# Expert outputs: scatter-add into token rows in place of gathers, with the combination rewritten

**Profile.** How to read it: one execution, slowest core, us unless ns; L and a number is a source line. 1 busy time by engine, 2 the same in 40 slices (tenths; PEclk the granted TensorE clock), 3 DMA queues, 4 the chain that set the end, 5 groups by cost and what they waited for, 6 DMA issues and landing times. The chain is left out here.

```text
span 7468.7 us, 88839 instructions
## 1 busy us (share of the span) xinstructions
PE 5841.8 (78%) x27576; PEld 3998.3 (54%) x27688; DVE 5272.3 (71%) x7003; ACT 3341.5 (45%) x5605; POOL 4175.0 (56%) x2356
## 2 busy tenths in 40 slices
PE   6888888888888788578788887888788887888632
PEld 4566556666655566445555555555555554555411
DVE  4554455445554455469999999999999999999644
ACT  2222222222222222246666666665666666666400
POOL 1111111111111111159999999999999999999776
PEclk8888788778888888788898888988888888988866
DMA  2000000000000000133323233232333323233332
GB/s 87 22 17 14 13 13 13 13 13 12 12 12 13 12 12 12 32 136 101 121 84 122 87 118 119 84 119 79 128 105 99 121 78 124 91 114 109 110 99 75
DMA packets 263153, 512.57 MB, mean 69 GB/s; under 512 B 65868, under 2 KB 150542, under 8 KB 261394
## 3 DMA queue, kind: packets, MB, share of 16 engines
q1 hardware_dynamic: 228882, 488.83, 19.9%
q0 software_dynamic: 25344, 9.45, 0.5%
q10 hardware_dynamic: 8448, 8.39, 0.3%
HBM read 473.24 MB, written 93.13 MB: 76 GB/s over the span
## 5 line engine op out<-in xcount | busy, mean ns | idle before, releaser
L1715 POOL TENSOR_TENSOR m_dBu<-m_u,m_BC 128x1024 f32<-128x1024 f32 x1024 | 2429.1, 2397 | 20.6 <-DVE m_psH L1801 14.1
L1625 ACT ACTIVATE m_psH<-m_dt,m_al 128x512 f32<-128x512 f32 x2048 | 1327.3, 682 | 892.5 <-DVE m_hC L1807 619.0
L1495 PE MATMUL m_psY<-m_ident,m_hC 128*128 128x128 f32 x8192 | 1223.3, 307 | 431.3 <-DVE m_hC L1807 431.3
L1801 DVE TENSOR_TENSOR_SCAN m_psH<-m_psH,m_dBu 128x512 f32<-128x512 f32 x1280 | 1491.6, 1211 | 94.6 <-ACT m_psH L1625 59.2
L1495 PEld LDWEIGHTS m_psY<-m_ident,m_hC 128*128 128x128 f32 x8192 | 1089.2, 160 | 685.4 <-DVE m_hC L1807 546.3
L470 POOL TENSOR_SCALAR sb_rstd<-sb_mv 128x4 f32<-128x4 f32 x33 | 7.6, 231 | 2122.3 <-DVE sb_mv L601 2122.3
L1404 PE MATMUL m_psP<-m_xT,m_wi 128*128 128x512 f32 x2112 | 988.7, 613 | 78.8 <-DMA m_wi<-conv_weights 78.8
L1705 POOL TENSOR_TENSOR m_hC<-m_hh,m_BC 128x1024 f32<-128x1024 f32 x384 | 906.9, 2362 | 193.4 <-DVE m_hh L1801 190.5
L545 ACT ACTIVATE sb_pr<-psS,sb_nmax 128x256 f32<-128x256 f32 (+2 forms) x1280 | 431.6, 422 | 1086.5 <-DVE sb_nmax L658 1034.4
L1801 DVE TENSOR_TENSOR_SCAN m_hh<-m_psH,m_dBu 128x512 f32<-128x512 f32 x768 | 894.4, 1206 | 22.2 <-DVE m_yo L1773 11.9
L1807 DVE TENSOR_TENSOR m_hC<-m_psH,m_BC 128x1024 f32<-128x1024 f32 x640 | 783.9, 1225 | 79.0
(11 more groups left out here) (266 smaller groups left out, 8090.2 us busy)
## 6 DMA issues: line engine op xcount, KB each, us to landing
m_BC<-mixer_inputs SPq DMA_DIRECT2D x264, 1024.0 KB, 7.7
m_wi<-conv_weights SPq DMA_DIRECT2D x134, 512.0 KB, 3.2
sb_xa<-x SPq DMA_DIRECT2D x17, 512.0 KB
m_xT<-xn_feature_major SPq DMA_DIRECT2D x17, 512.0 KB, 4.9
m_wz<-f_win SPq DMA_DIRECT2D x17, 512.0 KB, 4.2
mixed_rows<-m_yo SPq DMA_DIRECT2D x17, 512.0 KB, 9.9
expert_rows<-sb_zero SPq DMA_DIRECT2D x8, 1024.0 KB, 12.9
sb_xr<-x SPq DMA_DIRECT2D x16, 512.0 KB
```

The costliest lines, as they stand in the source:

```text
L1495: ins = t.matmul(psY[:, i * P:(i + 1) * P], hC[:, v % NC, k, i * P:(i + 1) * P], ident[:, :], start=False, stop=(j == SUM_ORDER[-1] and k ...
L1625: ins = a.activation(psH[:, w % 2, k, :], dt[:, m, :], ACT.Exp, scale=al[:, d, m, 2 * j + k:2 * j + k + 1])
L1715: dBu_ok.raised_by(g.tensor_tensor(dBu[:, w % NB, :, :], u[:, m % 2, :].unsqueeze(1).to_broadcast([P, 2, S]), BC[:, j, 0, :, :], ALU.mult))
L1801: ins = v.tensor_tensor_scan(h[:, k, :], psH[:, w % 2, k, :], dBu[:, w % NB, k, :], 0.0, ALU.mult, ALU.add)
```

**Old kernel.**

| what | value |
|---|---|
| time, median of 3 | 7473.56 us (7462.83 to 7487.06) |
| profiled execution, its own time | 7470.43 us |
| its span in the profile | 7468.7 us |
| PE busy over the span | 5841.8 us (78%) |
| VectorE busy | 5272.3 us (71%) |
| GpSimd busy | 4175.0 us (56%) |
| ScalarE busy | 3341.5 us (45%) |
| mean DMA rate | 69 GB/s |

**Computes.**

```python
def experts(x, gate_w, bias, W1, W3, W2, sw1, sw3, sw2):   # E=32, K=4, C=256
    X = x.reshape(-1, D)
    scores = jax.nn.sigmoid(X @ gate_w.T)
    _, idx = jax.lax.top_k(scores + bias[None, :], K)
    w = jnp.take_along_axis(scores, idx, axis=-1)
    w = w / jnp.clip(jnp.sum(w, axis=-1, keepdims=True), 1e-12, None)
    eid = idx.reshape(-1)
    onehot = (eid[:, None] == jnp.arange(E)[None, :]).astype(jnp.int32)
    pos = jnp.take_along_axis(jnp.cumsum(onehot, axis=0) - 1, eid[:, None], axis=1)[:, 0]
    valid, posc = pos < C, jnp.minimum(pos, C - 1)
    xe = zeros((E, C, D)).at[eid, posc].add(where(valid[:, None], repeat(X, K, axis=0), 0))
    h = silu(einsum('ecd,edi->eci', xe, W1)) * einsum('ecd,edi->eci', xe, W3)
    ye = einsum('eci,eid->ecd', h, W2)
    yrows = ye[eid, posc] * where(valid, w.reshape(-1), 0)[:, None]
    out = yrows.reshape(-1, K, D).sum(axis=1)
    return out + silu(X @ sw1.T) * (X @ sw3.T) @ sw2.T

x = x + attention(ln(x)) * silu(ffn(ln(x)))          # layer 0
x = x + mixer(ln(x)) * silu(experts(ln(x)))          # layer 1; mixer: two-way state-space scan
```

**Change tried.** A row in `expert_rows` grows from 256 to 289 values: the token's normalised row, its 32 dense gate weights (zero where the expert was not chosen), and its token number. Unused slots carry a token number out of bounds. An expert's phase loads the row, its own weight column and the token number, multiplies its output by the weight on ScalarE, and GpSimd adds the rows to `expert_sums` in DRAM with two accumulating indirect DMAs, in step 2 of the next phase. `expert_sums` is set to zero during layer 0. The combination reads 512 KB of these sums per sequence in place of the gathers, has three input buffers and doubled working tiles, is unrolled, and interleaves its stages across sequences. The mixer's weight loads are split over two queues, the weaving starts after its own four loads, the first weights come straight from the woven tile in SBUF, and the store to `conv_weights` runs beside the first phase's start.

```diff
+ROW = D + E + 1
...
-                sp.wait_ge(made, 1)
-                sp.dma_start(XE.rearrange("(p n) d -> p n d", p=P)[:, 0:8, :],
-                             zero[:, :].rearrange("p (n d) -> p n d", d=D)).then_inc(zeroed, 16)
-                for k in range(1, E * CAP // P // 8):
-                    sp.dma_start(XE.rearrange("(p n) d -> p n d", p=P)[:, 8 * k:8 * k + 8, :],
-                                 zero[:, :].rearrange("p (n d) -> p n d", d=D)).then_inc(zeroed, 16)
-                sp.wait_ge(zeroed, 16 * (E * CAP // P // 8))
+                sp.wait_ge(made, 2)
+                for k in range(0, E * CAP // P, EMPTY):
+                    n = min(EMPTY, E * CAP // P - k)
+                    sp.dma_start(XE.rearrange("(p n) d -> p n d", p=P)[:, k:k + n, :], empty[:, 0:n, :]).then_inc(zeroed, 16)
+                sp.wait_ge(zeroed, 16 * -(-(E * CAP // P) // EMPTY))
...
-                    sp.wait_ge(slot_ok.sem, slot_ok.value(b, 1))
-                    sp.dma_start(slots_dram[bass.ds(b, 1), :, :].rearrange("a p n -> (a p) n"),
-                                 slot[:, :, :].rearrange("p a b -> p (a b)")).then_inc(stored.sem, 16)
-                    sp.dma_start(gates_dram[bass.ds(b, 1), :, :].rearrange("a p n -> (a p) n"),
-                                 gout[:, :, :].rearrange("p a b -> p (a b)")).then_inc(stored.sem, 16)
+                    sp.dma_start(rows(YT, b), empty[:, 0:NBLK, 0:D]).then_inc(stored.sem, 16)
...
-                        for j in range(NBLK):
-                            link(v.tensor_tensor(tmp[:, j, :, :], hot[:, j, :, :],
-                                                 sc[:, j, :].unsqueeze(1).to_broadcast([P, TOPK, E]), ALU.mult))
-                        link(v.tensor_reduce(gw[:, :, :], tmp[:, :, :, :], axis=AX.X, op=ALU.add))
-                        link(v.tensor_reduce(gsum[:, :], gw[:, :, :], axis=AX.X, op=ALU.add))
+                        link(v.tensor_tensor(dense[:, :, :], sel[:, :, :], sc[:, :, :], ALU.mult))
+                        link(v.tensor_reduce(gsum[:, :], dense[:, :, :], axis=AX.X, op=ALU.add))
                         link(v.tensor_scalar(gsum[:, :], gsum[:, :], 1e-12, None, ALU.max))
                         link(v.reciprocal(gsum[:, :], gsum[:, :]))
-                        link(v.tensor_tensor(gw[:, :, :], gw[:, :, :],
-                                             gsum[:, :].unsqueeze(2).to_broadcast([P, NBLK, TOPK]), ALU.mult))
+                        link(v.tensor_tensor(xn2[:, :, D:D + E], dense[:, :, :],
+                                             gsum[:, :].unsqueeze(2).to_broadcast([P, NBLK, E]), ALU.mult))
+                        link(v.tensor_scalar(token[:, :], token[:, :], float(S), None, ALU.add))
+                        link(v.tensor_copy(xn2[:, :, D + E:ROW].bitcast(U32), token[:, :].unsqueeze(2)))
...
-                        link(v.tensor_copy(slot[:, :, :], slotf[:, :, :]))
-                        link(v.tensor_scalar(keep[:, :, :], slotf[:, :, :], float(E * CAP), None, ALU.is_lt))
-                        tell(v.tensor_tensor(gout[:, :, :], gw[:, :, :], keep[:, :, :], ALU.mult), slot_ok)
+                        tell(v.tensor_copy(slot[:, :, :], slotf[:, :, :]), slot_ok)
...
+            first += [(plain[:, d], A[n + "_win"].rearrange("(t p) n -> p t n", p=P)[:, :, 0:DI]),
+                      (taps[:, d], A[n + "_cwT"].partition_broadcast(P))]
+            second += [(wout[:, d], A[n + "_wout"].rearrange("(t p) n -> p t n", p=P)),
+                       (cb[:, d], A[n + "_cb"]), (db[:, d], A[n + "_db"]), (dd[:, d], A[n + "_dd"])]
+            third += [(al[:, d], A[n + "_al"].rearrange("(t p) n -> p t n", p=P)),
+                      (wx[:, d], A[n + "_wx"].rearrange("(t p) n -> p t n", p=P)),
+                      (wdt[2 * NS:, d], A[n + "_wdt"])]
+        third += [(gam[:, :], A["gam"].partition_broadcast(P)), (bet[:, :], A["bet"].partition_broadcast(P))]
...
-                for t, s in loads:
+                for t, s in first:
+                    sp.dma_start(t, s).then_inc(raw_in, 16)
+                for t, s in second:
                     sp.dma_start(t, s).then_inc(w_in, 16)
-                sp.wait_ge(w_in, 16 * len(loads))
-                sp.wait_ge(woven_ok, 2 * TAPS * KD)
-                for d in range(2):
-                    for m in range(M):
-                        sp.dma_start(WC[d, m], woven[:, d, m].rearrange("p t k c -> p (t k c)")).then_inc(w_in, 16)
-                sp.wait_ge(w_in, 16 * (len(loads) + 2 * M))
...
+                for t, s in third:
+                    act.dma_start(t, s).then_inc(w_in, 16)
+                act.wait_ge(w_in, 16 * (len(second) + len(third)))
...
-                dve.wait_ge(w_in, 16 * len(loads))
+                dve.wait_ge(raw_in, 16 * len(first))
...
+                def first_weights(dn, m):
+                    sp.dma_start(wi[:, m % 2, :, :, :].rearrange("p t k c -> p (t k c)"),
+                                 woven[:, dn, m].rearrange("p t k c -> p (t k c)")).then_inc(wi_in[m % 2].sem, 16)
...
                 def expert_in(b, d):
-                    sp.wait_ge(y_out.sem, y_out.value(b, 16 * d))
-                    sp.dma_start(xe[:, :, :], XE[bass.ds(2 * CAP * b + CAP * d, CAP), :].rearrange("(j p) d -> p j d", p=P)
-                                 ).then_inc(x_in.sem, 16)
+                    sp.wait_ge(y_out.sem, y_out.value(b, 16 * CB * (d + 1)))
+                    rows = XE[bass.ds(2 * CAP * b + CAP * d, CAP), :].rearrange("(j p) n -> p j n", p=P)
+                    sp.dma_start(xe[:, :, :], rows[:, :, 0:D]).then_inc(x_in.sem, 16)
+                    sp.dma_start(weight[:, :].unsqueeze(2), rows[:, :, bass.ds(D + 2 * b + d, 1)],
+                                 allow_slow_non_contiguous=True).then_inc(x_in.sem, 16)
...
+                    sp.dma_start(token[:, :].unsqueeze(2), rows[:, :, D + E:ROW].bitcast(U32),
+                                 allow_slow_non_contiguous=True).then_inc(x_in.sem, 16)
...
-                def expert_out(b, d):
-                    sp.wait_ge(ye_ok.sem, ye_ok.value(b, d + 1))
-                    sp.dma_start(YE[bass.ds(2 * CAP * b + CAP * d, CAP), :].rearrange("(j p) d -> p j d", p=P), xe[:, :, :]
-                                 ).then_inc(y_out.sem, 16)
...
+                    if pl.b is None:
+                        sp.wait_ge(wc_out, 16 * 2 * M)
+                        for c in range(2):
+                            sp.wait_ge(wi_in[c].sem, 16 * 3)
...
-                        ye_ok.raised_by(a.activation(xe[:, :, :].rearrange("p j d -> p (j d)"), o, ACT.Copy))
+                        for j in range(CB):
+                            ins = a.activation(xe[:, j, :], o[:, j * D:(j + 1) * D], ACT.Copy, scale=weight[:, j:j + 1])
+                        ye_ok.raised_by(ins)
...
+                act.wait_ge(woven_ok, 2 * TAPS * KD)
+                for d in range(2):
+                    for m in range(M):
+                        act.dma_start(WC[d, m], woven[:, d, m].rearrange("p t k c -> p (t k c)")).then_inc(wc_out, 16)
...
+                def scatter():
+                    for j in range(CB):
+                        g.indirect_dma_start(
+                            out=YT.rearrange("b s d -> (b s) d"),
+                            out_offset=bass.IndirectOffsetOnAxis(ap=token[:, j:j + 1], axis=0),
+                            in_=xe[:, j, :], in_offset=None, bounds_check=B * S - 1, oob_is_err=False,
+                            compute_op=ALU.add).then_inc(y_out.sem, 16)
...
+                                if w == SCATTER_AT:
+                                    pool.wait_ge(ye_ok.sem, pl.ph(ye_ok, 1, 0))
+                                    pool.sem_inc(alone_p, 1)
+                                    scatter()
...
+        R = 3
         sw_h = sb("sw_h", [P, 3, 2 * P], BF16)
         sw = sb("sw", [P, 3, 2 * P])
-        xT = sb("xT", [P, 2, KD, S])
-        x1 = sb("x1", [P, 2, NBLK, D])
-        s1 = sb("s1", [P, 2, NBLK, D])
-        hs = sb("hs", [P, S])
-        hT = sb("hT", [P, S])
-        slot = sb("slot", [P, 2, NROW], U32)
-        gates = sb("gates", [P, 2, NROW])
-        yr = sb("yr", [P, 2, NROW, D])
-        acc = sb("acc", [P, NBLK, D])
-        g1 = sb("g1", [P, NBLK, D])
+        xT = sb("xT", [P, R, KD, S])
+        x1 = sb("x1", [P, R, NBLK, D])
+        s1 = sb("s1", [P, R, NBLK, D])
+        yt = sb("yt", [P, R, NBLK, D])
+        hs = sb("hs", [P, 2, S])
+        hT = sb("hT", [P, 2, S])
+        acc = sb("acc", [P, 2, NBLK, D])
+        g1 = sb("g1", [P, 2, NBLK, D])
...
-                        for r in range(NROW):
-                            g.indirect_dma_start(
-                                out=yr[:, c, r, :], out_offset=None, in_=YE,
-                                in_offset=bass.IndirectOffsetOnAxis(ap=slot[:, c, r:r + 1], axis=0),
-                                bounds_check=E * CAP - 1, oob_is_err=False).then_inc(y_in[c].sem, 16)
...
```

(180 more changed lines are left out.)

108 lines of the change are left out of this document (21 added, 87 removed).

**After the run.** Change in run time: -2.9%.

The changed kernel takes 7246.05 us (median of 8 runs, 7221.24 to 7285.24) against 7463.63 us for the kernel before (median of 8): a ratio of 0.9707, with a 95% interval of 0.9683 to 0.9731. The execution that was profiled took 7236.26 us and its span is 7234.4 us, against 7468.7 us. Medians are over all runs of a kernel, while ratios leave out the runs in a slower state, which were none here and one of the four with the sums in the old order.

A forecast was written before the change was run, and what follows sets the result against it. Each changed place was taken as bounded differently: the combination by GpSimd's gathers, the mixer's start by weight waits, the mixer by busy VectorE and GpSimd. 7474 - 210 - 40 - 5 + 40 = 7259, rounded to 7255 us, between 7180 and 7340.

The forecast's parts named there:

- the combination: Last stage, 16 sequences: without gathers, 11 us per sequence plus 15 us filling and draining, 190 us for 400, saving 210 us.
- the start of the mixer: Before the mixer: loading the weaving's inputs first and feeding the first weights from SBUF saves about 40 us.
- the mixer: 32 phases: two scatters each on GpSimd cost 2.7 us a phase, 86 us in all, half hidden: 40 us lost.
- Layer 0: Attention layer: fewer short VectorE operations and small stores, but scattered rows and zero fill grow 13%: 5 us saved.
- The strongest adverse case: Mixer: late accumulating scatters hold the convolution-weight queue, 32 phases stall 10 us each, 320 us, giving 7540 us; slower 0.04.

The follow-up runs named there:

- the sums in the old order: The changed kernel with its combination put back in the old order, still reading the sums with one add per sequence: 7225.63 us, ratio 0.9708.

**Why the prediction was right, and where its terms were not.**

**The total.** 7255 us were predicted, between 7180 and 7340, and 7246 us measured. The net of -215 us is close to the measured -218 us, in part by luck: the combination saved 42 us more than was forecast, and the start of the mixer 23 us less, and the mixer lost what was forecast by another mechanism.

**The main cause, stated in full.** The kernel is faster because its combination fell from 413.0 to 160.6 us, and this because the 256 gathers on GpSimd are gone. With the new, interleaved order and its three buffers given to the kernel before, gathers kept, the combination stayed at 411.6 us and the kernel at 1.0002 of its time; with the gathers gone from the changed kernel and the old, serial order put back, the combination took 197.1 us. So 216 of the 252 us are the gathers and their additions, and 36 us are the new order, which pays only once the gathers are gone.

**The combination, predicted 190 us.** The mechanism was right, that the gathers set the pace, and the saving was 42 us too small. Of these, 13 us are the length before, 413 us counted from the mixer's end and not 400. The other 29 us are the time left: 11 us per sequence and 15 us of filling were taken, and in the chain of the changed kernel eight sequences took 76.3 us, 9.5 us each. TensorE's granted clock rose from 0.64 to 0.80; its matmuls of 128x256 fell from 57.9 to 30.3 us in all, and those of 128x512 went from 68.0 to 74.0 us. What sets the pace now is a loop: a load of TensorE's input (7.3 us), its matmuls (about 8 us), VectorE's result, and the next load, which SyncE's one queue held back until a buffer was free (87.5 us of waits). The DMA engines are 78% busy in it at 266 GB/s. The Trainium skill, page "SBUF — State Buffer", section "SBUF: two separate sides", names about 358 GB/s between HBM and one core; this stage's mean of 266 GB/s lies below it, one stretch of it (7090 to 7100 us) shows 359 GB/s, and no run here shows the limit by itself.

**The start of the mixer, predicted -40 us, measured -16.8 us.** The step that failed was to read two waits as time of this stage: VectorE's 44.5 us and TensorE's 78.8 us. In the kernel before, VectorE had been idle since 3121.7 us, but its loads were first issued at 3148.3 us and its weaving began at 3166.2 us: only 18 of the 44.5 us belonged to the loads, and the new order of loading cut them to 12. Feeding the first weights from SBUF took the step from the last weaving to the first matmul from about 19.5 to 9 us. From there to the first scan nothing changed.

**Layer 0, predicted -5 us.** The traces show -10.9 us, but with the dropped VectorE operations put back (29 us of work) the stage ended only 1.2 us later, while the same code ended up to 120 us apart in single traces, at granted clocks of 0.84 and 0.81. The term can't be told from the clock.

**The mixer, predicted +40 us, measured +45.8 us: the right size for the wrong reason.** The prediction charged half of GpSimd's time for two scatters per phase, at a gather's 1.04 us; a scatter that adds takes 1.58 us. But GpSimd's time was hidden: with every scatter kept and one more wait on GpSimd the mixer took 3804.5 us, less than the 3813.6 us before. What was not hidden is an instruction of VectorE. Its product of two SBUF tiles (z by xc, 128 x 2048) runs while GpSimd works through its products. The timeline of the kernel before:

```profile
3404.84 6.74 POOL L1715 TENSOR_TENSOR m_dBu<-m_u,m_BC 128x1024 f32<-128x1024 f32 x2
3405.88 3.48 DVE L1831 TENSOR_TENSOR m_z<-m_z,m_xc 128x2048 f32<-128x2048 f32 x1
```

and of the changed kernel:

```profile
3377.33 2.88 POOL L1727 TENSOR_TENSOR m_hC<-m_hh,m_BC 128x1024 f32<-128x1024 f32 x1
3379.63 5.18 POOL L1737 TENSOR_TENSOR m_dBu<-m_u,m_BC 128x1024 f32<-128x1024 f32 x2
3380.21 6.77 DVE L1860 TENSOR_TENSOR m_z<-m_z,m_xc 128x2048 f32<-128x2048 f32 x1
```

Before, GpSimd's first product ends at about 3407.2 us; VectorE's then takes 2.2 us, and GpSimd's second waits for it, which is why two products of 2.35 us last 6.74 us. In the changed kernel GpSimd's pair ends at 3379.63 + 5.18 = 3384.81 us and VectorE's at 3386.98 us, again 2.2 us later: it waited for both. The page "SBUF — State Buffer" of the Trainium skill, section "SBUF: two separate sides", gives the rule: a VectorE instruction with two SBUF inputs and a GpSimd instruction that reads SBUF exclude one another for a whole instruction. The traces agree, with 3.49 us where VectorE waited for one and 7.14 us, in the mean, where it waited for two.

Why it waits for two is shown in part. After a scatter each GpSimd product is recorded 0.5 us longer and overlaps the next (2.88 us, with the next 2.30 us later), until the engine has once been idle; then it is 2.35 us again. In the changed kernel GpSimd had no idle moment between the scatter in step 2 and the gate product in step 10, and all 16 gate products took 6.4 us or more. With one more wait in step 8, and the scatters kept, the mean fell to 3.56 us and the mixer to 3804.5 us from 3859.4 us; with the scatters left out they were 3.48 us and 3809.8 us. So the scatters are shown to be the cause of the loss, and one wait that breaks GpSimd's run of products behind them to remove it.

That the missing idle moment is what matters has much for it. In the four traces with scatters and no such wait, the longer records stood beside the gate product in all 64 phases, and it waited for two every time. It is not only a matter of when the product starts: in the variant with the routing operations put back one started 1.03 us after a GpSimd product did, as those of the kernel before (1.04 us), and still took 6.17 us. But a full rule it is not: with the added wait 14 products took 2.98 us, while two took 7.6 us, although GpSimd had been idle for 0.7 and 0.6 us in step 8 and its products were back at 2.35 us. What made these two wait is open. That GpSimd asks for its next turn before it gives up the last is only what the overlap suggests.

**The strongest adverse case**, scatters that land late and starve the convolution weights, did not come: the queue did wait for them, 285.8 us in 32 times and 15.0 us at most, against 236.8 us for the plain stores before; but neither in the kernel before nor in the changed one did TensorE wait for those weights once the mixer's phases had begun.

**What stays open:** the first direction's phases were 17 us shorter in all after the change (1909.5 to 1892.6 us), which nothing here explains.

**What to carry to other kernels.**

Find the engine that sets a stage's pace before improving the order around it: interleaving gained at most 1.4 us while the gathers were there and 36.5 us after. When work is added to an engine with slack, look past its own time at what its lost idle moments did for others, above all for an instruction whose mean changed though its code did not; here one added wait took 55 us off the mixer. Look also at the single instructions behind such a mean: 3.56 us were fourteen of 2.98 us and two of 7.6 us. And read a wait at a stage's border against the time when what it waits for was issued.

**What the runs showed of the hardware that was not expected.**

- An accumulating scatter of 128 rows of 1 KB held GpSimd for 1.58 us, a gather of the same size for 1.04 us, and a plain scatter of 1156-byte rows for 0.98 us.
- After an accumulating scatter, GpSimd's products were recorded at 2.88 us with starts 2.30 us apart, up to the next idle moment. In the kernel before, they were recorded at 2.35 us with starts 2.30 us apart as well. The sums of the two large groups of products rose all the same, from 2429.1 to 2483.7 us and from 906.9 to 967.0 us: longer records that overlap, not slower work.
- A VectorE product of two SBUF tiles (128 x 2048) beside GpSimd's products took 2.98 or 3.48 us where it waited for one of them, and 6.2 to 7.6 us where it waited for more, with 2.2 us of that its own.
- Layer 0 of the changed kernel and its variants, with the same code in it but for five added operations in one, ended between 3049 and 3171 us on more than one chip, with a granted clock between 0.84 and 0.81 over its first 3050 us.
